# Output projection moved from a stage of its own into the attention's head groups

## What was changed

The output projection becomes part of attention. In the last quarter of each group's plan stand four "out" jobs for the group before: 6 float16 matmuls of 256 columns each, through psG, copied by ScalarE to SBUF, from where GpSimd's queue adds them into x1 in DRAM with an accumulating DMA. The last group's four jobs run behind the last mix. project_out is gone, the mixes are no longer stored, and the second expert stage loads its input from x1 in DRAM as the first loads x. The loads in both expert stages are reordered: the first batch, then the constants, then the other batches. The opening has another order of projections and uses five PSUM banks in turn. The loops over batches and groups are written out. The stationary values V are 33 columns wide and no longer 64.

```diff
-        loaded, const_in, zeroed, zero_set, ones_set = (sem(n) for n in
-                                              ("loaded", "const_in", "zeroed", "zero_set", "ones_set"))
+        loaded = [sem(f"loaded{b}") for b in range(B)]
+        const_in, zeroed, zero_set, ones_set = (sem(n) for n in ("const_in", "zeroed", "zero_set", "ones_set"))
...
-            if xin is not None:
-                for b in range(B):
-                    sp.dma_start(X[:, b * GT:(b + 1) * GT, :],
-                                 xin.rearrange("(i p) c -> p i c", p=P)[:, b * GT:(b + 1) * GT, :]).then_inc(loaded, 16)
+            def load_batch(b):
+                sp.dma_start(X[:, b * GT:(b + 1) * GT, :],
+                             xin.rearrange("(i p) c -> p i c", p=P)[:, b * GT:(b + 1) * GT, :]).then_inc(loaded[b], 16)
+
+            load_batch(0)
...
+            for b in range(1, B):
+                load_batch(b)
...
-            if xin is not None:
-                dve.wait_ge(loaded, 16 * B)
+            dve.wait_ge(loaded[0], 16)
+            normalize(0)
             dve.wait_ge(const_in, 80)
             dve.wait_ge(base_set, 1)
-            normalize(0)
+            for b in range(1, B):
+                dve.wait_ge(loaded[b], 16)
...
+           + [("plain", n, c) for n in ("k", "w", "q") for c in range(HB)]
+           + [("turn", n, c, y) for n in ("q", "w") for c in range(HB) for y in range(2)] + [("chosen_k",)])
...
+FIRST_PROJECT = ([("turn", "q", c, y) for c in range(HB) for y in range(2)] + [("plain", "q", c) for c in range(HB)]
+                 + [("turn", "w", 0, y) for y in range(2)] + [("plain", "w", c) for c in range(HB)]
+                 + [("turn", "w", 1, y) for y in range(2)] + [("plain", "k", c) for c in range(HB)]
+                 + [("v", k, c) for k in range(2) for c in range(HB)] + [("chosen_v",), ("chosen_k",)])
...
+FIRST_BANKS = 1 + RING + HB
 PATIENCE = 0.05
-MAX_SPAN, ROW_AT = ((0.0, 0.7), (0.0, 0.7), (0.0, 0.7), (0.14, 0.78)), 0.86
+OUTS, OUT_SPAN = GT // 2, (3.0, 3.9)
+MAX_SPAN, ROW_AT = ((0.0, 0.7), (0.0, 0.7), (0.0, 0.7), (0.14, 0.78)), 0.84
...
+    queues[0] += spread([("G", "out", i) for i in range(OUTS)], *OUT_SPAN)
...
-    return with_ropes(PROJECT, 1) + [("MAX", 0, n) for n in range(NM)] + [("MERGE", 0), ("MAXROW", 0)]
+    return with_ropes(FIRST_PROJECT, 1) + [("MAX", 0, n) for n in range(NM)] + [("MERGE", 0), ("MAXROW", 0)]
...
-        V, VC = sb("V", [P, 2, HG, GT, 2 * DV]), sb("VC", [P, HG, P])
+        V, VC = sb("V", [P, 2, HG, GT, DV + 1]), sb("VC", [P, HG, P])
...
+        w_out = sb("w_out", [P, HL, G, C], F16)
+        res = o_inv[:, 0:2, :].rearrange("p k (i x) -> p (k i) x", x=BANK)
...
+        def first_bank(q):
+
+            free = [psG[:, :]] + [psS[:, r, :] for r in range(RING)] + [psO[:, c * BANK:(c + 1) * BANK] for c in range(HB)]
+            return free[q % FIRST_BANKS if q < FJ - 1 else 0]
...
-            def store_mix(n):
-
-                sp.wait_ge(mix_done, n * 2 + 2)
-                row = s["mixed"][n] if isinstance(n, int) else s["mixed"][bass.ds(n, 1)].rearrange("n p c -> p (n c)")
...
+            sp.dma_start(parts4[:, 1, 0:2, :].rearrange("p a n -> p (a n)").rearrange("p (g c) -> p g c", g=G),
+                         s["w_proj"].rearrange("(g p) c -> p g c", p=P)).then_inc(w_out_in, 16)
...
-            with sp.Fori(0, B * G) as n:
-                nxt = sp.snap((n + 1) % (B * G))
-                after = sp.snap((n + 2) % (B * G))
-                here, next_batch = sp.snap(n + 0), sp.snap(nxt // G)
-                batch = sp.snap(((n + (B * G - 1)) % (B * G)) // G)
-                moved, used = sp.snap(here * (64 * HG)), sp.snap(here * 5)
+            for n in range(B * G):
...
+            def add_result(n, i, copied):
+
+                pool.wait_ge(g_act, copied)
+                rows = s["x1"].rearrange("(n i t p) c -> n i p t c", n=B, i=OUTS, p=P)
+                pool.dma_start(rows[(n - 1) // G, i], res[:, i, :].rearrange("p (t c) -> p t c", t=2),
+                               accum_op=ALU.add).then_inc(result_in, 16)
...
-            with pool.Fori(0, B) as batch_:
+            for batch_ in range(B):
...
+                        if x[0:2] == ("G", "out") and n:
+                            add_result(n, x[2], n * NA + (FA + out_act(x[2])))
...
+            for i in range(OUTS):
+                add_result(B * G, i, B * G * NA + FA + i + 1)
...
+                if n > 1:
+                    dve.wait_ge(result_in, 16 * OUTS * (n - 1))
...
+            dve.memset(psO[:, :], 0.0).then_inc(o_zeroed, 1)
+            dve.wait_ge(w_out_hi, 1)
+            dve.scalar_tensor_tensor(w_out[:, 1, :, :], w_proj[:, :, :], WSC, w_out[:, 0, :, :], ALU.mult, ALU.subtract).then_inc(w_out_lo, 1)
...
+            def out_job(i, q, bank=psG):
+
+                act.wait_ge(g_mm, q)
+                act.activation(res[:, i, :], bank[:, :], ACT.Copy, scale=1.0 / (QSC * WSC)).then_inc(g_act, 1)
...
+            for i in range(OUTS):
+                out_job(i, B * G * NJ + FJ + i + 1, psM[:, i, :] if i < MAX_BANKS else psG[:, :])
...
+            def out_job(n, i, bank=psG):
+
+                for t in range(2):
+                    tile = slice((2 * i + t) * P, (2 * i + t + 1) * P)
+                    for a, b in PRODUCTS:
+                        last = pe.matmul(bank[:, t * C:(t + 1) * C], mix[:, a, tile], w_out[:, b, (n - 1) % G, :],
+                                         start=(a, b) == HIHI, stop=(a, b) == LOHI)
                 last.then_inc(g_mm, 1)
...
-                        last = pe.matmul(psO[64 * k:64 * k + 64, a:(c + 1) * BANK], V[:, k, j, p, :],
+                        last = pe.matmul(psO[64 * k:64 * k + DV + 1, a:(c + 1) * BANK], V[:, k, j, p, :],
...
-            a = d = done = 0
-            before = None
+            a = d = done = q = 0
+            before, ahead = None, []
             for x in first:
                 if x[0] == "G":
-                    if before is not None:
-                        bank_free(before, a, d)
-                    project(x)
+                    if q >= FIRST_BANKS:
+                        bank_free(*ahead[q - FIRST_BANKS])
+                    project(x, first_bank(q))
+                    q += 1
...
+                        if kind == "G" and x[1] == "out":
+                            pe.wait_ge(mix_done, n * 2 + 2)
+                            out_job(n, x[2])
+                        elif kind == "G" and x[1] != "chosen_o":
...
-def project_out(nc, X, dram, s):
...
+            pe.wait_ge(mix_done, B * G * 2 + 2)
+            for i in range(OUTS):
+                out_job(B * G, i, psM[:, i, :] if i < MAX_BANKS else psG[:, :])
...
-        attention(nc, consts, s)
+        attention(nc, consts, dram)
     with nc.cleanup_on_exit(), nc.sbuf_tensor("X2", [P, NT, C], F32) as X:
-        project_out(nc, X, dram, s)
-        ffn(nc, "2", X, dram, consts, None, out)
+        ffn(nc, "2", X, dram, consts, s["x1"], out)
```

More of the change, by code:

```diff
@@ L1249, in step @@
             wide = item[1:3] in (("v", WINDOW_KEYS), ("plain", "w"), ("turn", "w"))
-            self.product(0.9 if item[1] == "chosen_o" else 1.28 if wide else 0.64)
+            self.product(0.9 if item[1] == "chosen_o" else 0.7 if item[1] == "out" else 1.28 if wide else 0.64)
             if item[1] != "turn":
@@ L1380, in attention @@
         m_seen, hidden = sem("m_seen"), sem("hidden")
+        w_out_in, w_out_hi, w_out_lo, result_in, o_zeroed = (sem(n) for n in ("w_out_in", "w_out_hi", "w_out_lo", "result_in", "o_zeroed"))
         v_copied, o_out, o_moved = sem("v_copied"), sem("o_out"), sem("o_moved")
@@ L1383, in attention @@
         sums_in, inverse, inverse_out, inverse_in = (sem(n) for n in ("sums_in", "inverse", "inverse_out", "inverse_in"))
-        weighed, mix_done, mix_stored = (sem(n) for n in ("weighed", "mix_done", "mix_stored"))
+        weighed, mix_done = (sem(n) for n in ("weighed", "mix_done"))
         set_, set_sums, inverted = sem("set"), sem("set_sums"), sem("inverted")
@@ L1413, in chosen_o_job, with out_act @@
             return jobs.index(("G", "chosen_o", j)) + 1
+        def out_act(i):
+            return acts[jobs.index(("G", "out", i))]
         def chosen_o_act(j):
             return acts[chosen_o_job(j) - 1]
+        w_proj = parts4[:, 1, 0:2, :].rearrange("p a n -> p (a n)").rearrange("p (g c) -> p g c", g=G)
+        def first_bank(q):
+            free = [psG[:, :]] + [psS[:, r, :] for r in range(RING)] + [psO[:, c * BANK:(c + 1) * BANK] for c in range(HB)]
+            return free[q % FIRST_BANKS if q < FJ - 1 else 0]
         def weights(at, rows, *dims):
@@ L1499, in staged @@
                 if not isinstance(m, int):
-                    split_all, roped_all = sp.snap(split_all), sp.snap(roped_all)
+                    split_all, roped_all = (split_all), (roped_all)
                 sp.wait_ge(g_dve, split_all)
                 sp.wait_ge(roped, roped_all)
-            def store_mix(n):
```

(104 more changed lines are left out.)

33 lines of the change are left out of this document (16 added, 17 removed).

## What the kernel has to compute

```python
x = x + 0.5 * ffn(layernorm(x), Wr, W1, W2)
x = x + attn(layernorm(x), ...)
x = x + 0.5 * ffn(layernorm(x), Wr, W1, W2)

# the end of attn, and all of it that the change moves:
out = g[:, 0] * a1 + g[:, 1] * a2 + g[:, 2] * a3      # (B, 16 heads, T, 32)
out = out.transpose(0, 2, 1, 3).reshape(B, T, 16 * 32)
return out @ w_proj                                   # (512, 256)
```

## The kernel as it stood

| what | value |
|---|---|
| time, median of 3 runs (lowest to highest) | 3427.71 us (3425.41 to 3437.33) |
| the profiled execution: its own time, its span | 3424.37 us, 3422.6 us |
| TensorE busy, of the span | 2903.8 us (85%) |
| TensorE busy in the stretch 1300 to 1860 us (attention) | 541.15 of 560 us, granted clock 1.00 |
| TensorE busy from 620 to 690 us (opening) | 35.80 of 70 us, granted clock 0.57 |
| DMA engines' busy share from 1300 to 1860 us | 0.30 |
| L1975, values by probabilities, float32: TensorE busy, one weight load of 64 columns | 587.3 us, 136 ns |
| L2022, a float32 weight load of 24 columns | 91 ns (median) |

### One profiled run, no edit

One profiled execution on the slowest core, in us unless ns is written; L12 is line 12 of the kernel. 1 busy time (PEld: TensorE's weight loads), 2 busy tenths in 40 slices (PEclk: granted clock), 3 DMA queues, 4 the chain that ended last, 5 costly groups with the idle time before them and its releaser, 6 DMA issues. The chain is left out here.

```text
span 3422.6 us, 59142 instructions
## 1 busy us (share of the span) xinstructions
PE 2903.8 (85%) x18981; PEld 1567.9 (46%) x18981; DVE 1748.8 (51%) x4468; ACT 1302.8 (38%) x2731; POOL 946.9 (28%) x711
## 2 busy tenths in 40 slices
PE   4499543479999999999999999999999999554898
PEld 4377333134444444444444444444444444244576
DVE  5555363245555555555554555555555555325643
ACT  2255230124444434444444444444444444202343
POOL 3622110213314223042130421412314223004522
PEclk9999765579999999999999999999999999875899
DMA  5563321133141331423314224143141431444541
GB/s 195 168 174 80 113 97 56 52 110 98 53 110 50 110 93 50 115 63 91 102 40 121 81 67 106 39 117 97 53 111 41 119 94 49 120 169 155 175 115 19
DMA packets 178629, 330.92 MB, mean 97 GB/s; under 512 B 49997, under 2 KB 121225, under 8 KB 171687
## 3 DMA queue, kind: packets, MB, share of 16 engines
q1 hardware_dynamic: 154620, 296.42, 29.4%
q0 software_dynamic: 16768, 25.18, 3.4%
q10 hardware_dynamic: 6955, 5.64, 0.5%
HBM read 174.43 MB, written 65.25 MB: 70 GB/s over the span
## 5 line engine op out<-in xcount | busy, mean ns | idle before, releaser
L1870 ACT ACTIVATE a_prob<-a_psS 128x512 f32<-128x512 f32 (+3 forms) x1536 | 729.5, 490 | 842.9 <-PE a_psS L1955 644.9
L1699 DVE CUSTOM_DVE_ANT_0 a_psM<-a_psM,a_hide 128x128 f32<-128x128 f32 (+3 forms) x1040 | 506.7, 501 | 300.1 <-PE a_psM L1940 296.0
L1975 PE MATMUL a_psO<-a_prob,a_V 128*64 128x512 f32 (+3 forms) x3072 | 587.3, 499 | 0.0
L1702 DVE TENSOR_REDUCE a_parts<-a_psM 128x1 f32<-128x512 f32 x520 | 358.2, 689 | 156.7 <-PE a_psM L1940 150.1
L1435 POOL TENSOR_TENSOR a_o_val<-a_o_val,a_o_inv 128x1024 f32<-128x1024 f32 x48 | 111.5, 2352 | 632.5 <-DMA a_o_inv<-s_inverses 632.5
L1951 PE MATMUL a_psS<-a_Q,a_K 99*128 99x512 f16 (+3 forms) x768 | 255.2, 332 | 29.9 <-issue 10.7
L1975 PEld LDWEIGHTS a_psO<-a_prob,a_V 128*64 128x64 f32 x3072 | 181.2, 136 | 205.2 <-issue 158.8
L1951 PE MATMUL a_psS<-a_Q,a_KW 99*128 99x512 f16 (+3 forms) x768 | 255.6, 333 | 13.9 <-ACT a_prob L1870 7.7
L1940 PE MATMUL a_psM<-a_K,a_Q 96*128 96x512 f16 (+3 forms) x780 | 240.1, 332 | 17.6 <-DMA a_K<-s_kr 17.3
L1952 PE MATMUL a_psS<-a_Q,a_KW 96*128 96x512 f16 (+3 forms) x768 | 253.0, 329 | 0.0
L1952 PE MATMUL a_psS<-a_Q,a_K 96*128 96x512 f16 (+3 forms) x768 | 252.6, 329 | 0.0
(11 more groups left out here) (305 smaller groups left out, 4715.2 us busy)
## 6 DMA issues: line engine op xcount, KB each, us to landing
a_Q<-a_Qs SPq DMA_DIRECT2D x204, 128.0 KB, 2.7
a_KW<-a_Ws SPq DMA_DIRECT2D x204, 128.0 KB, 2.7
a_o_inv<-s_inverses SPq DMA_DIRECT2D x51, 512.0 KB
a_W<-s_wsplit SPq DMA_DIRECT2D x18, 1024.0 KB, 5.0
a_XB<-s_xt SPq DMA_DIRECT2D x18, 1024.0 KB, 6.8
a_K<-s_kr SPq DMA_DIRECT2D x68, 256.0 KB, 3.2
1w<-in_L_ffn_W SPq DMA_DIRECT2D x16, 1024.0 KB, 7.6
a_o_val<-a_o_raw SPq DMA_DIRECT2D x128, 128.0 KB
```

The costliest lines, as they stand in the source:

```text
L1699: ins = dve.tensor_tensor_reduce(scored, scored, hide[:, BANK - w:BANK], 1.0, -3.0e38, ALU.add, ALU.max, parts[:, k, c, i:i + 1])
L1702: ins = dve.tensor_reduce(parts[:, k, c, i:i + 1], scored, AX, ALU.max)
L1870: act.activation(prob_of(p)[:, k, at - p % PROBS * P:end - p % PROBS * P], tile, ACT.Exp, scale=EXP_SCALE).then_inc(exp_done, 1)
L1975: last = pe.matmul(psO[64 * k:64 * k + 64, a:(c + 1) * BANK], V[:, k, j, p, :], prob_of(p)[:, k, a - p % PROBS * P:(c + 1) * BANK - p % PR ...
```

## Forecast, written ahead of the run

TensorE was taken to bound the kernel in attention, and chains of waits to set the time behind it and in its opening. Terms -57 + 12 + 45 - 22 - 11 - 12 = -45 us gave 3382 us, range 3350 to 3418.

## On the chip

The edit saved 1.4% of the run time.

The changed kernel takes 3381.93 us (median of four runs, 3376.10 to 3387.68), the kernel before 3429.46 us: a ratio of 0.9859, with a 95% interval from 0.9831 to 0.9886.

| from | to | before, us | after, us | difference | forecast |
|---|---|---|---|---|---|
| start | opening's first matmul | 620.5 | 623.8 | +3.3 | 0 |
| that | first scores (opening) | 93.3 | 60.7 | -32.6 | -22 |
| that | last values (the 16 groups) | 2244.3 | 2269.7 | +25.4 | +45 - 11 - 12 = +22 |
| that | last mix finished | 44.2 | 42.3 | -1.9 | 0 |
| that | second expert stage | 70.0 | 17.4 | -52.6 | -57 |

What follows compares the result with a forecast made beforehand.

Steps and rivals of the forecast that it cites:

- TensorE bounds the groups, so moved matmuls are not free: In attention's 16 groups: 24 projection matmuls more in each add 2.8 us per group, 45 us in all, on TensorE.
- The stage behind attention: From last mix to second expert stage: 70 us removed, 13 us of remaining work put in its place, 57 us saved.
- the input's reload: Start of the second expert stage: it must now load its input, so its first scatter comes later; 12 us go back.
- The loop ends, sized at 11 us: In attention's loops: each of three loop ends costs a 3.6 us pause; writing the loops out saves 11 us.
- The narrower V, sized at 12 us: V's float32 weight load falls from 136 ns towards 91 ns; where loads are not hidden, an estimated 12 us saved.
- The opening, sized at 22 us: Attention's opening: last keys' rotation and repacking early, values last, and banks not emptied one by one; 22 us saved.
- The way to a slower result: In the groups: jobs sharing psG and accumulating transfers stop TensorE another 5 us each, 80 us more, 3462 us; slower: chance 0.10.

## Afterwards

### Why the prediction was right in the sum, and wrong in three of its terms

The forecast of 3382 us was met, 3381.93, with the wrong shares, and that is luck. The written-out loops and the opening gave more than forecast (37 us in place of 11, 32.6 in place of 22); the narrower V gave nothing in place of 12, and the jobs in the groups, the end of attention and the opening's start cost some 13 us more than forecast. So the kernel gained some 37 us more than forecast in two places and 25 less in others, which would make it 12 us faster than the forecast; as it was not, some 12 us were lost elsewhere. The traces place 5 of them in the groups, where TensorE makes longer stops (the last paragraph of this section); the others were not placed.

**The main cause** of the 47 us is not the projection. With everything of the change but the projection's move, the kernel took 3373.9 us against 3428.7, no slower than with it (3381.9). What gained is the loops written out, which alone took the kernel before to 3391.4 us, 37 us less, and the opening, 32.6 us shorter by the traces and begun 3.3 us later. The opening was not run alone; with its five banks taken back to one, the changed kernel took 23.5 us more.

**TensorE bounds the groups, so moved matmuls are not free: right.** Forecast were 45 us in the groups. Against the kernel with the projection put back the groups are 50.5 us longer in the two profiled executions. Of the last 15 groups, those with a granted clock of 1.00 throughout took 139.5 us on average with the projection's matmuls (six groups) and 136.8 without (ten): 2.7 us for each, where 2.8 was forecast. The others, nine against five, are longer: in them TensorE ran at its lower clock for a time (the last section has one).

**The stage behind attention: right, a little short.** 70.0 us became 17.4, forecast were 13; the input's reload cost 11.8 us where 12 stood, because the first scatter again waits for zeros queued behind the input. The 13 were an estimate that no row gave. Between the profiles without and with the move it won 52.0 us here and paid 50.5 in the groups, 12.2 at the next stage's start and 3.3 ahead of the opening, behind the loading and splitting of the projection's weights; the other differences are below 1 us. That is a loss of some 13 us in the two profiled executions and of 8 by the medians, which is within the intervals: the runs show no gain from the move, and cannot tell a loss of some us from none.

**The loop ends, sized at 11 us: the step that failed most.** The trace was read only where the engine stood idle, three times 3.6 us. Written out alone the loops gave 37 us. The traces put 33 us in 15 groups: 4.6 us at each of three loop ends, where after the pause TensorE also ran at its lower clock for a time (at the first of them its 512-column matmuls take 0.60 to 0.64 us, 0.39 elsewhere), and 1.3 us in every group. The 1.3 us are put down to the arithmetic on registers that stood ahead of the waits (1600 operations of 32 ns for the row maxima alone), which the profile does not count as busy; no run took it away and left the loops. With TensorE's loop alone written out the gain was 17 us, so about half belongs to the other engines' queues. Their branches back took only 0.04 to 0.07 us each. Which of the queues it is was not tried.

**The narrower V, sized at 12 us: wrong.** Its load fell from 136 to 110 ns, and V at 33 columns alone left the time as it was (ratio 0.9999, 0.9990 to 1.0008). The busy time that went became idle time: 7.3 us less in the same 2230 us. The forecast counted 12 us for loads that are not hidden, and no row gave their share. The busy time on the values fell by 12.2 us between the two profiles, as if the forecast were met: only the run of this part alone shows that it is not. V now takes 8,448 bytes of a partition in place of 16,384, and the projection's split weights take 4,096 (both by their shapes); whether the change needed that room was not tried.

**The opening, sized at 22 us: right in kind, short in size, and mostly by the other half.** It fell by 32.6 us. With the new order but one bank, the kernel took 3405.4 us, 23.5 more; by the traces five banks are worth 21.1 us and the order 10.8. The forecast leaned on the keys' early rotation, whose wait at the end fell only from 17.3 to 12.7 us; the greater part was the 0.7 to 1.4 us for which each projection waited until the one bank was emptied.

**The way to a slower result did not come.** It was said that the jobs' single bank and the accumulating transfers would stop TensorE for 5 us in each group. In the changed kernel's groups no wait of note is on that bank: TensorE's waits there are for ScalarE's exponentials and for the row maxima's transfer.

```profile
PE a_psS L2006 <- ACT a_prob L1914: 37.1, 32, 2.3
PE a_psS L2006 <- DMA a_Q<-a_max_rows: 6.8, 20, 0.9
```

(In the list of waits: who waited for whom, us in total, times, the longest.) In total the waits for the exponentials are not new: between 840 and 2900 us they took 34.3 us in the kernel before (63 waits) and 34.0 in the changed one (29). But before, and with V or the loops changed alone, none was longer than 1.3 us; now they reach 2.3 us, and 2.9 with the move undone. By elimination that leaves the plan's new order, with and without the projection's move. The chain of one is read from the trace and was not tested by a run of its own: GpSimd, in its order of work, finishes the mix before it turns the first queries, ScalarE waits for them ahead of its exponentials, and TensorE for these.

```profile
889.09 2.13 POOL L1469 TENSOR_TENSOR a_o_inv<-a_o_val,a_o_inv 128x1024 f16<-128x1024 f32 x1
...
893.22 1.26 POOL L1622 TENSOR_TENSOR a_parts<-a_parts 128x512 f32<-128x512 f32 x1
```

```profile
894.51 1.06 ACT L1852 ACTIVATE a_Qs<-a_parts 128x1024 f16<-128x1024 f32 x1 [6.21 <-POOL a_parts L1622]
```

```profile
895.79 0.29 PE L2006 MATMUL a_psS<-a_Q,a_KW 99*128 99x128 f16 x1 [1.82 <-ACT a_prob L1914]
...
896.68 0.63 PE L2007 MATMUL a_psS<-a_Q,a_KW 96*128 96x512 f16 x1
```

These are GpSimd, ScalarE and TensorE in the changed kernel's timeline. After the stop of 1.82 us a 512-column matmul takes 0.63 us, where 0.38 is usual. So the new order seems to have a price of its own: with the projection's move undone, 15 groups took 2069.3 us, against 2064.1 with the loops alone written out, though that profile caught the fastest of its four executions and the other the slowest.

### What to carry to other kernels

Moving a stage into a loop that the same engine already bounds wins only the chain of waits around the stage; count what it pays in the loop and what the next stage must now load, before calling it a saving. Work that no page counts as busy, such as register arithmetic ahead of waits and a loop's branch, is best priced by writing the loop out alone and timing it. A fall in an engine's busy time, or in one instruction's duration, is no gain until the part runs alone.

### What the runs showed of the hardware that was not expected

- A loop's branch back took 3.6 us on TensorE's queue (83 ns when not taken), and the groups at loop ends were 4.6 us longer. The same loop's branch took 0.04 to 0.07 us on ScalarE, VectorE and GpSimd, and that of the projection's much shorter loop 0.23 us on TensorE. The Trainium skill, "Advanced Engine Details and Errata", Control Flow Timing, puts a compare-and-branch at about 108 ns; the trace differs for TensorE's branches back, and the measurement decides.
- The stop of TensorE of 1.82 us at 894 us in the changed kernel was followed by its lower level, 1.2 GHz (granted clock 0.50 from 895.8 to 902.0 us). But a longer stop was not always: after this one the matmuls keep their usual times, and the granted clock of its group, 1964.6 to 2104.4 us, is 1.00.

```profile
2022.89 0.23 PE L2006 MATMUL a_psS<-a_Q,a_KW 99*128 99x128 f16 x1 [2.31 <-ACT a_prob L1914]
...
2023.60 0.38 PE L2007 MATMUL a_psS<-a_Q,a_KW 96*128 96x512 f16 x1
```

  What decides between the two the runs do not show. Two neighbouring groups, one with a stretch at the lower level and one without, with the same 896 matmuls:

```profile
980.30:1125.00 144.70, 141.06 (x896) 63.14 (x894) 76.09 (x201) 63.89 (x129) 43.25 (x34) 0.96 0.33 85
1125.00:1263.70 138.70, 136.12 (x896) 62.11 (x894) 76.18 (x201) 63.87 (x129) 43.26 (x34) 1.00 0.34 88
```

  At a granted clock of 0.96 the group is 6.0 us longer than at 1.00, 4.9 of it busy time: more than the 2.7 us that the projection's matmuls add to a group.
- The accumulating transfers (64 of 256 KB, 77 us of GpSimd's queue) went on beside the groups with no wait of TensorE put down to them.
